# Later pacing points for the row gathers of a DLRM tower

### What is the reference?

```
e = stack([tbl_f[ids[:, f]] for f in range(26)], axis=1)      # (2048, 26, 128)
all_emb = concatenate([r_bottom_output[:, None, :], e], axis=1)
gram = einsum('bfd,bgd->bfg', all_emb, all_emb)
h = concatenate([gram[:, TRIU_I, TRIU_J], r_bottom_output], axis=1)   # 351 + 128
h = maximum(h @ W_top1 + b_top1, 0)     # 512
h = maximum(h @ W_top2 + b_top2, 0)     # 256
y = h @ W_top3                          # 1
```

### What does the change do?

The lead is now given for each tile: 30 for tiles 0 and 1 and 60 for tiles 13 to 15, as before, and 0 in place of 30 for tiles 2 to 12. Steps "layer1" are added to those that a gather may wait for. In GpSimd's program such a step is waited for by the count of filled accumulators.

```diff
-LATE_TILES = 13
-PACE_LEAD = (30, 60)
+PACE_LEAD = [30] * 2 + [0] * 11 + [60] * 3
+assert len(PACE_LEAD) == TILES
...
         now += LENGTH[step[0]]
         grams += step[0] == "gram"
-        if step[0] == "gram":
+        if step[0] in ("gram", "layer1"):
             ended.append((now, step))
     for t, begin in begins:
-        paces.append(max(((end, step) for end, step in ended if end <= begin - PACE_LEAD[t >= LATE_TILES]),
+        paces.append(max(((end, step) for end, step in ended if end <= begin - PACE_LEAD[t]),
                          default=(0, None))[1])
...
                 elif kind == "lookup":
                     pool.wait_ge(accumulated, visited(x))
+                elif kind == "layer1":
+                    pool.wait_ge(accumulated, FILL["layer1", x, y] + 1)
                 else:
                     pool.wait_ge(grammed, x * TILE_CHUNKS + y + 1)
```

### What did one profiled run look like?

How to read it: one execution, slowest core, us unless ns; L and a number is a source line. 1 busy time by engine, 2 the same in 40 slices (tenths; PEclk the granted TensorE clock), 3 DMA queues, 4 the chain that set the end, 5 groups by cost and what they waited for, 6 DMA issues and landing times.

```text
span 361.2 us, 8580 instructions
## 1 busy us (share of the span) xinstructions
PE 338.8 (94%) x3422; PEld 278.0 (77%) x3422; DVE 235.4 (65%) x312; ACT 231.0 (64%) x298; POOL 251.2 (70%) x261
## 2 busy tenths in 40 slices
PE   6999999999999999999999999897895997799996
PEld 5788888887877878887888787775874886578896
DVE  3999999999888858698788946322241411534352
ACT  3798988889897757699979732357322465223332
POOL 5777777778777777777777777777777777771110
PEclk9899999999999999999999999999898999899999
DMA  7967787665996689978787539434584425424200
GB/s 206 265 201 202 217 255 228 192 195 142 329 272 180 214 268 354 298 192 253 218 222 221 154 113 333 164 98 115 146 324 158 109 61 149 119 53 106 68 19 1
DMA packets 32475, 66.94 MB, mean 185 GB/s; under 512 B 15945, under 2 KB 16243, under 8 KB 31924
## 3 DMA queue, kind: packets, MB, share of 16 engines
q1 hardware_dynamic: 24108, 49.40, 43.3%
q0 software_dynamic: 8064, 16.31, 17.4%
q10 hardware_dynamic: 264, 0.69, 0.7%
HBM read 52.43 MB, written 13.93 MB: 184 GB/s over the span
## 4 chain that ended last, share of the span: by engine, by line
PE 64%; DMA 12%; ACT 8%; issue 5%; POOL 4%; DVE 3%; SPq 3%; ACTq 0%; DVEq 0%; POOLq 0%
PE acc L672 18%; PE acc L673 17%; PE gram L703 7%; DMA rows<-in_tbl,index 6%; PE acc L708 6%; PE turned L685 5%; PE acc L710 5%; PE acc L709 5%; POOL rows L639 4%; ACT h L817 2%; DMA square<-products 2%; DMA table_raw<-in_tbl 2%; DVE onehot L952 2%; DMA wanted<-in_onehot_ids 2%; SPq L500 2%
## 5 line engine op out<-in xcount | busy, mean ns | idle before, releaser
L639 POOL DMA_INDIRECT rows<-in_tbl,index x248 | 248.0, 1000 | 77.5 <-issue 61.2
L952 DVE TENSOR_SCALAR onehot<-wanted,row_number 125x1029 fp32r<-125x1029 int32 (+3 forms) x137 | 151.2, 1152 | 10.6 <-PE acc L673 5.5
L672 PE MATMUL acc<-onehot,table_hi 125*128 125x512 f32 x336 | 135.8, 404 | 2.1 <-DVE table_lo L946 1.8
L673 PE MATMUL acc<-onehot,table_lo 125*128 125x512 f32 x288 | 114.8, 399 | 0.0
L672 PEld LDWEIGHTS acc<-onehot,table_hi 125*128 125x128 f32 x336 | 63.8, 190 | 18.1 <-DVE table_lo L946 2.1
L703 PEld LDWEIGHTS gram<-features 128*54 128x54 f32 x2048 | 59.5, 134 | 13.5 <-issue 11.5
L703 PE MATMUL gram<-features 128*54 128x52 f32 x2048 | 66.4, 220 | 2.4 <-ACT features L789 1.3
L673 PEld LDWEIGHTS acc<-onehot,table_lo 125*128 125x128 f32 x288 | 55.1, 191 | 12.1
L817 ACT ACTIVATE h<-wanted,row_number 125x1029 f32<-125x1029 int32 x42 | 48.8, 1163 | 18.8 <-PE acc L673 17.0
L685 PE MATMUL turned<-identity,rows 128*128 128x128 f32 x248 | 40.2, 286 | 10.5 <-DMA rows<-in_tbl,index 8.5
L820 ACT ACTIVATE onehot<-h,row_number 125x1029 fp32r<-125x1029 f32 x42 | 48.6, 1157 | 1.4
(11 more groups left out here) (49 smaller groups left out, 289.3 us busy)
## 6 DMA issues: line engine op xcount, KB each, us to landing
wanted<-in_onehot_ids SPq DMA_DIRECT2D x20, 518.0 KB, 5.0
parked<-staged SPq DMA_DIRECT2D x32, 256.0 KB
table_raw<-in_tbl SPq DMA_DIRECT2D x17, 448.0 KB
looked<-parked SPq DMA_DIRECT2D x2, 2816.0 KB, 12.6
square<-products SPq DMA_DIRECT2D x62, 84.5 KB
rows<-in_tbl,index POOLq DMA_INDIRECT x248
looked<-parked SPq DMA_DIRECT2D x1, 2560.0 KB, 11.1
pairs<-in_tbl SPq DMA_DIRECT2D x3, 448.0 KB
```

Of the source, the lines that this page charges most:

```text
L639: pool.indirect_dma_start(out=rows[:, n % ROWS_RING, i, :], out_offset=None, in_=gathered[f], in_offset=bass.IndirectOffsetOnAxis(ap=index ...
L672: pe.matmul(to, table_hi[0:ROW_PARTS, v % HIGH_RING, c, :], of, start=(c == 0), stop=False)
L673: last = pe.matmul(to, raw_table(v, low=True)[0:ROW_PARTS, c, :], of, start=False, stop=(c == CHUNKS - 1))
L952: return dve.tensor_scalar(column[:, rows], ids_of(v, slice(0, ROW_PARTS))[:, rows], row_number[0:ROW_PARTS, c:c + 1], None, ALU.is_equal)
```

### What were the times without the change?

| | before |
|---|---|
| time, median of 3 (us) | 361.05 (360.96 to 362.41) |
| the profiled execution's own time (us) | 363.22 |
| its span (us) | 361.2 |
| TensorE matmuls busy | 338.8 us (94%) |
| GpSimd busy | 251.2 us (70%), 248.0 of it in the 248 gathers |
| VectorE busy | 235.4 us (65%) |
| ScalarE busy | 231.0 us (64%) |
| chain that ended last, largest shares | TensorE 64%, DMA 12%, ScalarE 8%, GpSimd 4% |

### What happened to the run time?

Run time went up by 0.61%.

Repeated beside each other on the chip, the kernel before took 363.49 us (median, 360.96 to 372.29) and the changed one 366.39 us (362.14 to 374.89). The comparison, which leaves out disturbed runs that the two medians hold, gives a ratio of 1.0061 with a 95% interval of 1.0039 to 1.0083: slower by 0.0061 x 363.49 = 2.2 us (1.4 to 3.0). The 361.05 us known ahead was the median of three runs at the low end of what this kernel takes. The profiled execution of after is among the faster ones of its kernel (364.21 us), so the traces show how the time is lost, and the ratio how much.

The account below looks back on a forecast made before the run. The prediction took the end of GpSimd's nearly gapless gather stream as what the last tiles wait for. It summed 361.05 + 0.7 (tile 2) + 0.4 (near tile 12) = 362.2 us, range 360.2 to 365.2.

Parts of the forecast that it names:

- stream without gaps: GpSimd's gathers, 1.25 us each: a nearly gapless stream doesn't make up what it loses, and the last tiles wait for its end.
- the finer points: Layer steps added to the gathers' pacing points make these finer; no time of their own in the sum.
- The first term: Tile 2's start: TensorE some 8 us behind the estimate, gathers some 7, so held by about 1 us, once; 0.7 us summed.
- The second term: Near tile 12, after stalls on rows: estimated margin of 2 us with an error as large; 0.4 us put there.
- The 8.85 us: Time rows were on their way before a transpose at 274.85 us, read as the stream setting the pace late in the kernel.
- The rival: Later gathers leave DMA engines to table loads, land sooner, save a few row waits: 359.0 us; faster by over 0.5%, chance 0.12.

### Why was the prediction wrong?

**The cause.** Gather 234 of 0 to 247, the second of tile 15, has a new point, which is the step of TensorE that a gather waits for: the first layer-1 step of the block of tiles 8 to 11, which TensorE runs right behind the last gram of tile 13. The gather stood still for 3.03 us, and TensorE later waited 2.50 us for the last rows. With the layer steps of this block alone taken off the points, the changed kernel took 0.9984 (0.9957 to 1.0012) of the time before; with that one point alone added to the kernel before, 1.0119 (1.0081 to 1.0157); with the same gather put on the next layer-1 step, which ends some 6.6 us later, 1.0267 (1.0191 to 1.0342).

**How 2.5 us come about.** In the changed kernel the layer step ends at 309.41 us. From there TensorE takes 17.1 us until it needs the last rows (326.5 us). GpSimd needs 0.5 us to start gather 234, 13 x 1.25 = 16.2 us to come to the last gather, and 2.9 us until its rows are used: 19.6 us, 2.5 more. Both counts start at the same step, so the wait hardly depends on when it came: 2.50 us in the changed kernel, 2.46 us with the layer steps but the old leads, and 2.52 us with this one point in the kernel before. In the changed kernel's trace 1.5 us came on top, as TensorE ran some matmuls at its lower level (0.43 us each in place of 0.23) behind the wait.

**What held.** The prediction said that GpSimd's gathers form a stream without gaps, whose end the last tiles wait for, so that a held gather costs its time at the end. That is the way in which the time was lost, though the hold was another than the two it priced. In the kernel before, the last tiles did not yet wait, but nearly: the last gather starts at 326.27 us, so by the 2.9 us that its rows took after they are there at 329.2 us, and TensorE transposes the last seven tables' rows from 328.86 to 329.61 us. I estimate that less than 0.5 us of a hold was free there. The direction, a small loss, was right, but the two places that were priced (0.7 us at tile 2, 0.4 us near tile 12) gave nothing that was measured, so this is luck: 1.1 us on 361.05 was forecast, 2.2 us (1.4 to 3.0) on 363.49 measured. The forecast of 362.2 us lies 4.2 us under the measured median of 366.39 us. Of this, 2.4 us are the base: the three first runs have a median of 361.05 us, all runs of the same kernel one of 363.49 us. The other 1.8 us are the change, 2.9 us between the two medians in place of 1.1.

**The step that failed.** The prediction looked for the harm in tiles 2 to 12, whose lead was cut, and named the finer points in half a sentence. Tiles 13 to 15, whose lead of 6 us stayed, got no term of the sum, though nine gathers of tile 15 move to a layer step. There the term had to be, and by the runs it is the whole 2.2 us. Gather 234 waited for the last gram of tile 13 before and waits for the layer step behind it now. In the program's estimate these end 3.0 us apart (289.3 and 292.3 us), and the gather begins at 298.4 us, 6.1 us after the later one. In the trace of after they end 7.5 us apart (301.9 and 309.4 us), since the layer step waited 2.76 us for its input and ran half of its matmuls at 0.43 us. It ended 17.1 us behind its estimate, while the stream would have brought the gather at 307.2 us, 8.8 us behind its own: 17.1 - 8.8 - 6.1 = 2.2 us short, and 2.7 us lost with the start of the gather. The trace of the kernel before had it all: the same step waited 2.53 us for its input, at a granted clock of 0.89 in 300 to 315 us, and ended at 312.26 us, while gather 234 started at 310.04 us:

```profile
308.33 0.50 PE L708 MATMUL acc<-pairs_hi,w_hi 128*128 128x512 f32 x1 [2.53 <-DVE pairs_lo L1009]
...
312.26 1.59 PE L685 MATMUL turned<-identity,rows 128*128 128x128 f32 x8
```

```profile
310.04 0.94 POOL L639 DMA_INDIRECT rows<-in_tbl,index  x1 [0.30 <-issue]
```

With 0.5 us from the step's end to the start of the gather, that gives a hold of 312.26 + 0.5 - 310.04 = 2.7 us.

**The first term, 0.7 us for tile 2.** It put the gathers 7 us behind the estimate and TensorE 8, which makes a hold of 1 us, and took 0.7 us of it into the sum without saying why. TensorE was right: the first chunk of the fifth lookup ended at 43.4 us, 8.4 us behind the 35.0 estimated. The gathers were not: the first one of tile 2 started at 46.49 us, 10.7 us behind its 35.8, so the point had passed 3.1 us earlier and nothing was held. The start of that one gather in the timeline of the kernel before settles it:

```profile
46.50 1.43 POOL L639 DMA_INDIRECT rows<-in_tbl,index  x1 [0.30 <-PE acc L673]
```

**The second term, 0.4 us near tile 12.** Its margin was as thin as said: with the new leads alone two gathers were held there by 0.9 us. It cost nothing that could be told from the noise (0.9993, 0.9961 to 1.0026, which leaves room for 0.9 us), and in the whole change the trace has no such gap. So the 0.4 us are neither shown nor refuted; that they play no part in the 2.2 us is shown by the old leads, with which the layer steps alone cost the same, 1.0061 (1.0034 to 1.0089). The 8.85 us that the prediction read as the way of the rows is one of the long ones: in that chain the rows of three gathers took 9.48, 3.23 and 8.85 us, and the last rows took 2.83 us in the chain of after. The same chain of the kernel before has no gather behind the 8.85 us, which land at 274.8 us, so "late in the kernel the stream sets the pace" held up to there and not to the end.

**The rival.** Later gathers that leave the DMA engines to other loads and save time were not seen: with the new leads alone the kernel took 0.9993 (0.9961 to 1.0026) of the time, and the 2 us that this way was to save lie outside the interval.

### What carries over to other kernels?

A throttle made of waits, placed by an estimated schedule, is only as safe as the worst-estimated step among its points. Before adding a kind of step, take from the trace when each such step really ends, and compare it with the start of what would wait for it, above all in the last tenth of the kernel. A hold of 3 us there made TensorE wait 2.5 us; what a hold of 0.9 us some 60 us earlier costs was below the noise.

### What did the runs show of the hardware?

In the changed kernel a gather of 128 rows kept GpSimd for 0.94 us in the median, with 0.30 us between two, whether or not it had a wait that had passed. The rows of the last one landed 2.83 us after its start, three times the usual record. The Trainium skill (Perfetto Trace Analysis, DMA Instruction — SWDGE (GPSIMD)) says that such an instruction's end is the end of writing descriptors and not of moving data; this trace agrees. A stream of gathers has to be judged by the landing, which was up to 9.48 us in the chain of the kernel before.

After TensorE's wait of 2.50 us in the changed kernel, matmuls came 0.23 us apart for 1.3 us and then seven of them 0.43 us apart, the lower of its two levels (2.4 and 1.2 GHz). The Trainium skill (TensorE: Matmul & The Clock Gate, HAM oscillation — how this bites in real kernels) describes waits for DMA behind which TensorE starts slow; here the drop came, but with a delay. In the trace of the kernel before with the one point added, a wait of 2.52 us at the same place was followed by no drop (granted clock 1.00 in 331 to 341 us, against 0.86 after the change); with the layer steps and the old leads it was 2.46 us and the drop came (0.85). So a wait of that length can cost 1.5 us more, or nothing.
